# Fillers and a key product for both halves of the partitions in a first attention, the last products split over two banks

### What does this kernel compute?

```python
# x: (8, 1024, 256); first a causal attention with one head of 64, then two layers of window attention and gated FFN
q, k, v = x @ wq + bq, x @ wk + bk, x @ wv + bv            # 256 -> 64
w = softmax(q @ k.T / 8 + causal_mask)
x = layernorm(x + (w @ v) @ wo + bo)
y = x
for l in range(2):                                          # 8 heads of 64, windows of 128
    q, k, v = split(shift_token(y) @ wqkv[l])               # 256 -> 3 * 512
    q, k = rotary_xpos(l2norm(q) * q_scale[l], l2norm(k) * k_scale[l])   # l2norm: t / clip(norm, 1e-12)
    y = y + local_attention(q, k, v) @ wo[l]                # this window and the one before
    a, g = split(layernorm(shift_token(y)) @ w1[l] + b1[l]) # 256 -> 2 * 682
    y = y + (a * gelu(g)) @ w2[l] + b2[l]
out = layernorm(x + y)
```

### What does the change do?

- 14 calls of two 128x128 products of zeros stand in TensorE's order, among the first attention's work, the first four ahead of everything else.
- The first attention's keys are made by a product of their own, whose weights hold wk twice, so that k stands in both halves of the partitions; q has a product of its own into the other bank. One copy each of k high and k low takes the place of two.
- Rows that were broadcast by the DMA (value and output bias, b2, table scales) come already repeated from HBM; the q and k biases come with their weights; only the last 128 columns of the causal mask are loaded, the others are set to zero by GpSimd.
- The down-projections of tiles 14 and 15 are interleaved by chunk, into two banks.
- The clip of the norms is a maximum over pairs, with the floor in the second place.
- The orders of all five engines are changed from beginning to end.

```diff
+        def stay_busy(n):
+            if n == 0:
+                pe.wait_ge(s_zeros, 1)
+            for _ in range(2):
+                pe.matmul(py[:, 0:P], zeros[:], zeros[:], start=True, stop=True)
...
-        def project_qk(n):
+        def project_k(n):
+            pe.wait_ge(xT_done, 2 * n + 2)
+            if n == 0:
+                pe.wait_ge(w_in, 16)
+            c = slice(n * 512, (n + 1) * 512)
+            for k in range(KE):
+                ins = pe.matmul(turn[0][:], wqk_s[:, k, D:3 * D], xT[:, k, c], start=k == 0, stop=k == KE - 1)
+            ins.then_inc(p_k, 1)
+        def project_q(n):
...
-                ins = pe.matmul(turn[n][:], wqk_s[:, k], xT[:, k, c], start=k == 0, stop=k == KE - 1)
+                ins = pe.matmul(turn[1][0:D], wqk_s[:, k, 0:D], xT[:, k, c], start=k == 0, stop=k == KE - 1)
...
-        def k_high(n, side):
+        def k_high(n):
+            act.wait_ge(p_k, n + 1)
+            act.activation(k_h[:, n * 512:(n + 1) * 512], turn[0][:], ACT.Identity, bias=bqk_s[:, 1:2]).then_inc(kh_done, 1)
...
-        def k_low(n, side):
+        def k_low(n):
+            dve.wait_ge(kh_done, n + 1)
+            dve.scalar_tensor_tensor(k_l[:, c], turn[0][:], bqk_s[:, 1:2], k_h[:, c].bitcast(F32), ALU.add, ALU.subtract)\
+                .then_inc(kl_done, 1)
...
-            sp.dma_start(bvo_s[:], bvo.partition_broadcast(P)).then_inc(bvo_in, 16)
+            sp.dma_start(bvo_s[:], bvo).then_inc(bvo_in, 16)
-            sp.dma_start(cm[:], cmask).then_inc(cm_in, 16)
+            sp.dma_start(cm[:, S - P:], cmask).then_inc(cm_in, 16)
...
-            dve.tensor_scalar(rt[:, n * H:(n + 1) * H], ss[:, n * H:(n + 1) * H], NORM_FLOOR, None, ALU.max)\
+            dve.tensor_reduce(rt[:, n * H:(n + 1) * H], ss[:, n * H:(n + 1) * H], AX.X, ALU.max)\
...
+        def narrow_last(f):
+            tiles = ((p_mix, 0), (p_val, P))
+            for n in range(HF):
+                pe.wait_ge(dve_gT, f.done(HF + 1, n + 1))
+                for bank, c0 in tiles:
+                    three_pass(pe, bank[:, 0:E], (gT_h[:, n, c0:c0 + P], gT_l[:, n, c0:c0 + P]),
+                               (w2[0][:, n], w2[1][:, n]), n == 0, False)
+            pe.wait_ge(dve_gT, f.done(HF + 1, HF + 1))
+            for bank, c0 in tiles:
+                pe.matmul(bank[:, 0:E], gT_h[:, HF, c0:c0 + P], w2[0][:, HF], start=False, stop=False)
+                pe.matmul(bank[:, 0:E], gT_l[:, HF, c0:c0 + P], w2[0][:, HF], start=False, stop=True).then_inc(pe_w2, 1)
```

The orders at the start of SyncE and TensorE, and at the end of VectorE and TensorE:

```diff
     a.load_x(0)
     a.load_ident()
     a.load_x(1)
-    a.load_wv()
+    a.load_wo()
     a.load_wqk()
     t.load_weights("q", 0, 0)
+    a.load_wv()
+    t.first_row(T(0))
+    a.load_x(3)
+    a.load_cmask()
+    a.load_x(2)
+    a.load_bvo()
+    a.load_tables()
     t.load_weights("k", 0, 0)
-    a.load_cmask()
-    a.load_tables()
-    a.load_bvo()
-    a.load_wo()
...
+    a.stay_busy(0)
+    a.stay_busy(1)
+    a.stay_busy(2)
+    a.stay_busy(3)
     a.turn_x(0)
     a.turn_x(1)
-    a.project_qk(0)
+    a.stay_busy(4)
+    a.stay_busy(5)
+    a.project_q(0)
+    a.project_k(0)
     a.project_v(0)
+    a.stay_busy(6)
     a.scores(0)
...
     t.gated_low(Q(7), 1)
-    t.final(T(11))
+    t.final_statistics(T(12))
...
+    t.final(T(12))
     t.gated(Q(7), 4)
+    t.final_statistics(T(13))
     t.gated(Q(7), 5)
     t.gated_low(Q(7), 4)
     t.gated_low(Q(7), 5)
-    t.final_statistics(T(12))
-    t.final(T(12))
-    t.final_statistics(T(13))
+    t.final(T(13))
     t.x_new(T(14))
-    t.final(T(13))
     t.final_statistics(T(14))
+    t.x_new(T(15))
     t.final(T(14))
-    t.x_new(T(15))
     t.final_statistics(T(15))
     t.final(T(15))
...
     t.widen(Q(7), 5)
+    pe.wait_ge(t_read.dve_oT, 16)
     pe.wait_ge(t_read.dve_x, 14)
-    t.narrow(T(14))
-    pe.wait_ge(t_read.dve_x, 15)
-    t.narrow(T(15))
+    t.narrow_last(Q(7))
```

More of the change, by code:

```diff
@@ L322, in q_low @@
             dve.wait_ge(qh_done, n + 1)
-            dve.scalar_tensor_tensor(q_hl[D:P, c], turn[n][0:D], bqk_s[0:D, 0:1],
+            dve.scalar_tensor_tensor(q_hl[D:P, c], turn[1][0:D], bqk_s[0:D, 0:1],
                                      q_hl[0:D, c].bitcast(F32), ALU.add, ALU.subtract).then_inc(ql_done, 1)
-        def k_low(n, side):
+        def k_low(n):
             c = slice(n * 512, (n + 1) * 512)
[L328 to L331, removed]
+            dve.wait_ge(kh_done, n + 1)
+            dve.scalar_tensor_tensor(k_l[:, c], turn[0][:], bqk_s[:, 1:2], k_h[:, c].bitcast(F32), ALU.add, ALU.subtract)\
+                .then_inc(kl_done, 1)
         def v_out(n):
@@ L1095, in x_new @@
                 dve.wait_ge(pool_res, e.done(1, 1 - LAYER))
-            dve.tensor_tensor(x_new_rows[:, e.window], p_mix[:, 0:E], x_new_rows[:, e.window], ALU.add).then_inc(dve_x, 1)
+            bank = p_val if e.g == TILES - 1 else p_mix
+            dve.tensor_tensor(x_new_rows[:, e.window], bank[:, 0:E], x_new_rows[:, e.window], ALU.add).then_inc(dve_x, 1)
         def final_statistics(e):
@@ L2012, in order_on_vector @@
     a.scale_wq()
-    a.k_low(0, 0)
-    a.k_low(0, 1)
     a.q_low(0)
+    t.weights_low("q", 0, 0)
+    a.k_low(0)
+    a.v_out(0)
     a.least(0)
     a.least(1)
-    t.weights_low("q", 0, 0)
+    a.least(2)
     a.inverse_sum(0)
-    a.least(2)
-    a.v_out(0)
+    a.least(3)
     a.inverse_sum(1)
-    a.least(3)
+    a.z_out(0)
     a.inverse_sum(2)
-    a.z_out(0)
-    t.weights_low("k", 0, 0)
-    a.inverse_sum(3)
-    a.z_out(1)
-    a.y_sum(0)
-    a.z_out(2)
-    a.statistics(0)
-    a.variance(0)
-    a.y_sum(1)
-    a.statistics(1)
+    a.inverse_sum(3)
+    a.y_sum(0)
+    a.z_out(1)
+    a.statistics(0)
+    a.y_sum(1)
+    a.variance(0)
+    a.statistics(1)
+    a.z_out(2)
+    t.weights_low("k", 0, 0)
     a.y_sum(2)
@@ L2121, in order_on_vector @@
     t.k_sin(T(3), 0)
+    t.least_of(T(1), 7)
     t.k_sin(T(3), 1)
+    t.q_cos(T(3))
     t.k_low(T(2))
+    t.o_low(T(0))
+    t.inverse_sums(T(1), 1)
+    t.x_low(T(4))
+    t.norms(T(3), 1)
+    t.q_low(T(2))
     a.least(6)
-    t.inverse_sums(T(1), 1)
+    t.norms(T(3), 0)
+    t.clip(T(3), 1)
+    t.middle(T(0))
     a.inverse_sum(5)
-    t.q_low(T(2))
-    t.norms(T(3), 1)
-    t.q_cos(T(3))
-    t.clip(T(3), 1)
+    a.inverse_sum(6)
+    a.z_out(5)
+    t.clip(T(3), 0)
     t.least_of(T(2), 0)
@@ L2134, in order_on_vector @@
     t.least_of(T(2), 3)
-    t.x_low(T(4))
     a.least(7)
-    t.norms(T(3), 0)
-    t.o_low(T(0))
-    t.q_low(T(3))
     t.least_of(T(2), 4)
     t.least_of(T(2), 5)
-    t.k_cos(T(4))
-    a.z_out(5)
+    t.least_of(T(2), 6)
+    t.least_of(T(2), 7)
+    a.inverse_sum(7)
+    a.y_sum(5)
     t.inverse_sums(T(2), 0)
-    t.middle(T(0))
-    t.least_of(T(2), 6)
-    a.inverse_sum(6)
-    t.clip(T(3), 0)
-    t.k_sin(T(4), 0)
-    t.k_sin(T(4), 1)
-    t.least_of(T(2), 7)
+    a.statistics(5)
@@ L2152, in order_on_vector @@
+    a.variance(5)
+    t.q_low(T(3))
+    t.statistics(T(0))
     t.k_low(T(3))
-    a.inverse_sum(7)
-    t.norms(T(4), 1)
-    a.y_sum(5)
+    a.normed(5)
     t.inverse_sums(T(2), 1)
     t.o_low(T(1))
-    t.clip(T(4), 1)
-    a.statistics(5)
-    t.least_of(T(3), 0)
-    t.least_of(T(3), 1)
-    t.statistics(T(0))
-    t.q_sin(T(4), 0)
-    a.variance(5)
-    t.least_of(T(3), 2)
-    t.least_of(T(3), 3)
-    a.normed(5)
-    t.middle(T(1))
-    t.q_sin(T(4), 1)
-    t.q_cos(T(4))
+    t.q_sin(T(4), 0)
@@ L2171, in order_on_vector @@
+    t.k_cos(T(4))
+    t.least_of(T(3), 0)
+    t.q_sin(T(4), 1)
+    t.k_sin(T(4), 0)
+    t.middle(T(1))
+    t.k_sin(T(4), 1)
+    t.least_of(T(3), 1)
+    t.least_of(T(3), 2)
+    t.q_cos(T(4))
+    t.least_of(T(3), 3)
+    t.norms(T(4), 1)
+    t.norms(T(4), 0)
+    t.clip(T(4), 1)
+    a.z_out(6)
     t.x_low(T(5))
-    t.norms(T(4), 0)
     t.least_of(T(3), 4)
-    a.z_out(6)
     t.least_of(T(3), 5)
+    a.y_sum(6)
+    t.least_of(T(3), 6)
     t.statistics(T(1))
-    t.least_of(T(3), 6)
@@ L2178, in order_on_vector @@
-    a.y_sum(6)
+    a.statistics(6)
+    a.variance(6)
+    t.least_of(T(3), 7)
     t.inverse_sums(T(3), 0)
-    a.statistics(6)
+    t.q_sin(T(5), 0)
+    t.q_sin(T(5), 1)
+    a.normed(6)
     a.z_out(7)
-    a.variance(6)
     t.clip(T(4), 0)
-    t.least_of(T(3), 7)
-    t.norms(T(5), 1)
-    a.normed(6)
+    t.q_cos(T(5))
+    a.y_sum(7)
     t.k_cos(T(5))
     t.inverse_sums(T(3), 1)
+    t.k_low(T(4))
     t.k_sin(T(5), 0)
-    t.k_low(T(4))
+    t.k_sin(T(5), 1)
+    a.statistics(7)
+    t.x_low(T(6))
@@ L2191, in order_on_vector @@
     t.q_low(T(4))
-    t.clip(T(5), 1)
-    t.k_sin(T(5), 1)
-    a.y_sum(7)
-    t.q_sin(T(5), 0)
-    a.statistics(7)
+    t.o_low(T(2))
+    t.norms(T(5), 1)
+    t.norms(T(5), 0)
     t.least_of(T(4), 0)
     t.least_of(T(4), 1)
+    a.variance(7)
+    t.middle(T(2))
     t.least_of(T(4), 2)
     t.least_of(T(4), 3)
-    a.variance(7)
-    t.x_low(T(6))
+    t.clip(T(5), 1)
     a.normed(7)
-    t.q_sin(T(5), 1)
-    t.o_low(T(2))
+    t.normed(T(0))
+    t.q_sin(T(6), 0)
```

(169 more changed lines are left out.)

1526 lines of the change are left out of this document (745 added, 781 removed).

### What did one profiled run look like?

One profiled execution on the slowest core, in us unless ns is written; L12 is line 12 of the kernel. 1 busy time (PEld: TensorE's weight loads), 2 busy tenths in 40 slices (PEclk: granted clock), 3 DMA queues, 4 the chain that ended last, 5 costly groups with the idle time before them and its releaser, 6 DMA issues.

```text
span 369.9 us, 8281 instructions; the slowest of 8 cores (361.8 to 369.9 us)
## 1 busy us (share of the span) xinstructions
PE 335.7 (91%) x2724; PEld 290.0 (78%) x2724; DVE 289.3 (78%) x824; ACT 284.1 (77%) x666; POOL 269.0 (73%) x282
## 2 busy tenths in 40 slices
PE   2788899899999999999999999899799999999873
PEld 1556687688887988988898789788688799999772
DVE  0368999888899988878979977985597977866464
ACT  2456567997878998998889989895999999853350
POOL 0077879899999898889767878696798868723313
PEclk9859999999999999999999999999899999999998
DMA  6970106002021058100030010007111210000001
GB/s 165 272 220 3 28 3 184 2 2 66 10 82 41 2 149 218 29 0 8 3 94 2 0 31 3 7 7 215 35 57 33 64 25 15 11 21 24 16 14 57
DMA packets 13246, 20.50 MB, mean 55 GB/s; under 512 B 2466, under 2 KB 7956, under 8 KB 13076
## 3 DMA queue, kind: packets, MB, share of 16 engines
q1 hardware_dynamic: 13204, 19.98, 19.8%
HBM read 13.68 MB, written 1.05 MB: 40 GB/s over the span
## 4 chain that ended last, share of the span: by engine, by line
PE 44%; DVE 16%; ACT 15%; issue 9%; DMA 9%; SPq 3%; POOL 2%; DVEq 1%; ACTq 0%; POOLq 0%
PE p_pair L156 8%; PE p_pair L158 6%; PE p_pair L157 6%; ACT prob L862 4%; DMA w_as_it_came<-in_w_all 4%; PE p_values L1201 4%; DMA a_bvo<-in_bvo 3%; PE p_mixed L156 3%; PE p_mixed L157 3%; PE p_mixed L158 3%; DVE prob L1015 2%; PE p_values L445 2%; PE p_turn L1182 2%; DMA x_mid_and_shifted<-x_mid_and_shifted 1%; PE p_turn L1162 1%
## 5 line engine op out<-in xcount | busy, mean ns | idle before, releaser
L862 ACT ACTIVATE prob<-prob,least 128x256 f32<-128x256 f32 (+1 forms) x128 | 62.4, 490 | 2.7 <-DVE least L1015 2.2
L1015 DVE CUSTOM_DVE_ANT_0 prob<-p_pair,mask,inv_norm 128x256 f32<-128x256 f32 (+1 forms) x128 | 55.2, 457 | 7.4 <-PE p_turn L1182 5.9
L730 POOL TENSOR_TENSOR inv_norm<-norm_clipped,minus_half 128x8 f32<-128x8 f32 x32 | 53.2, 1661 | 10.5 <-DVE norm_clipped L991 9.9
L156 PE MATMUL p_pair<-hT_h,w_h 128*128 128x256 f32 (+1 forms) x176 | 51.8, 294 | 3.0 <-DVE hT_l L1071 1.6
L158 PE MATMUL p_pair<-hT_h,w_l 128*128 128x256 f32 (+1 forms) x176 | 49.7, 282 | 0.0
L157 PE MATMUL p_pair<-hT_l,w_h 128*128 128x256 f32 (+1 forms) x176 | 49.6, 282 | 0.0
L156 PE MATMUL p_pair<-wqkv_h,xT_h 128*128 128x512 f32 x96 | 41.2, 429 | 5.8 <-DVE gated L1080 1.7
L157 PE MATMUL p_pair<-wqkv_l,xT_h 128*128 128x512 f32 x96 | 37.9, 395 | 0.0
L158 PE MATMUL p_pair<-wqkv_h,xT_l 128*128 128x512 f32 x96 | 37.8, 393 | 0.0
L156 PEld LDWEIGHTS p_pair<-hT_h,w_h 128*128 128x128 f32 (+1 forms) x176 | 33.2, 189 | 4.2 <-issue 2.0
L157 PEld LDWEIGHTS p_pair<-hT_l,w_h 128*128 128x128 f32 (+1 forms) x176 | 33.3, 189 | 0.1
(11 more groups left out here) (161 smaller groups left out, 1167.0 us busy)
## 6 DMA issues: line engine op xcount, KB each, us to landing
v_prev_first<-v_own_first SPq DMA_DIRECT2D x32, 128.0 KB, 2.5
wqkv_as_it_came<-in_w_all SPq DMA_DIRECT2D x6, 512.0 KB, 8.3
w_as_it_came<-in_w_all SPq DMA_DIRECT2D x4, 704.0 KB, 6.9
w_as_it_came<-in_w_all SPq DMA_DIRECT2D x2, 640.0 KB, 3.9
x_rows<-in_x SPq DMA_DIRECT2D x4, 256.0 KB, 9.3
rope_tab<-in_tab_base SPq DMA_DIRECT2D x1, 1024.0 KB, 10.1
wo_as_it_came<-in_w_all SPq DMA_DIRECT2D x2, 512.0 KB, 8.4
rope_tab<-in_tab_base SPq DMA_DIRECT2D x2, 512.0 KB, 4.5
```

What stands on the lines that cost most here:

```text
L156: pe.matmul(out, lh, rh, start=start, stop=False)
L730: pool.tensor_tensor(r[:, t.slot(2), heads], rt[:, heads], half[:, heads], ALU.pow).then_inc(pool_r[n], 1)
L862: act.activation(prob[:, h, cols], prob[:, h, cols], ACT.Exp, bias=least[:, h:h + 1], scale=-1.0, accum_out=rsum[:, h:h + 1]).then_inc(act ...
L1015: dve.tensor_tensor_reduce(prob[:, h, cols], p_score[h % 2][:, c0 + cols.start:c0 + cols.stop], mask[:, a.slot(2), cols], r[:, a.slot(2), ...
```

### How long did it take before?

| what | value |
|---|---|
| median of 3 runs | 373.96 us (373.36 to 374.93) |
| the profiled execution | 371.67 us |
| span of its slowest core in the profile | 369.9 us (cores: 361.8 to 369.9) |
| granted TensorE clock, the eight cores | 0.973 to 0.993 |
| busy: PE, DVE, ACT, POOL | 335.7, 289.3, 284.1, 269.0 us |
| DMA | 20.50 MB, mean 55 GB/s |

### What was expected?

The prediction took TensorE to bound the middle of the span, with priced terms at the two ends: -3 -1 +1 +1 -3 -1 = -6 us, so 368 us, range 362 to 375 us.

### Faster or slower?

The kernel now needs 4.4% less time.

| | before | after |
|---|---|---|
| median | 374.44 us (373.36 to 385.07, 4 runs) | 357.67 us (356.87 to 358.02, 4 runs) |
| ratio | | 0.9558, 95% interval 0.9526 to 0.9591 |
| profiled execution | 371.67 us | 356.87 us |
| span of the slowest core | 369.9 us | 355.1 us |
| cores | 361.8 to 369.9 us | 351.2 to 355.1 us |

The change is faster by 16.5 us (4.42% of 374.1 us). Forecast were 6 us and a range of 362 to 375 us; the direction held, the size did not. (A program on 8 cores has executions in which the cores of one die are slower; the median of before counts one of them, 385.07 us, and every ratio here, the mean of 374.1 us and all comparisons leave them out.)

What follows compares the result with a forecast made beforehand.

Steps and rivals of the forecast that it cites:

- clock kept up by fillers: Start, 10 to 30 us: fillers occupy TensorE's waits for the identity and first weights, keeping the clock up; 3 us less.
- value bias: Start: the bias of the values is issued after less data and ends its own wait of 1.1 us; 1 us less.
- doubled products: Start: doubled products add about 3.9 us of TensorE work but save narrow ScalarE and VectorE copies; 1 us more net.
- fillers among real work: Start: fillers that fall among real TensorE work cost 1 us more.
- end: Last tiles: products interleaved in two banks and two statistics rounds moved ahead start the last normalisation near 364.3; 3 us less.
- orders: Issue orders of all engines between the ends: unpriced, 1 us less counted for weights and tables that come in earlier.

### Why was the prediction right in direction and wrong in size?

The forecast was 6 us off 374 us, as -3 (clock kept up by fillers), -1 (value bias), +1 (doubled products), +1 (fillers among real work), -3 (end), -1 (orders). Measured were 16.5 us, ratio 0.9558, and 357.67 us lies below the range of 362 to 375.

**The main cause** is the new issue orders together with the parts that need them; the orders were the step that failed most, priced at 1 us and measured, with the changed loads, at 11.5 us. With an early value bias, the separate key product, the new clip of the norms (`tensor_reduce` over pairs for `tensor_scalar`) and the split end all put into the old kernel, and the other orders left as they were, only 5.0 us were gained (ratio 0.9865, 0.9815 to 0.9915). The other 11.5 us (0.9865 less 0.9558, of 373.0 us; some 2 us either way by the two intervals) came with the new orders of the five engines, the fillers and the changed loads; the fillers do not carry them, since the changed kernel without them took 355.4 and 355.8 us, beside 371.7 us of the kernel before. Averaged over the eight cores, the old orders with the four parts reach the first keys of layer 0 at 36.0 us and the new ones at 31.6, and need 309.6 against 306.3 us from there to the sum of tile 13.

**What the orders did in the middle** can be read from the traces, though no run has it alone. In the old order ScalarE waits for the weights of the up-projections, 1.6 to 6.0 us over the cores before and still 2.1 to 5.2 us with the four parts put in; with the new orders no core waits. The loads themselves are the same, but SyncE issues the first of layer 1's at 230.7 us in place of 249.9 (slowest cores). The cores that waited longest also had the longest middle: 313.7 to 315.3 us where the wait was 5.4 us or more, 310.3 to 311.6 us on the other five. The forecast had one microsecond for weights and tables that come in earlier.

**The parts don't add up.** Inside the new orders they carry much: without the key product the changed kernel lost 7.7 us (ratio 0.9765), with the old clip 4.8 us (0.9686). Alone in the old kernel the key product made it slower (1.0084), and so did the early bias (1.0084).

**The fillers and the clock: wrong, and this was the reasoning that the forecast leaned on.** The step said that the clock had fallen after the waits for the identity and the first weights, and that the fillers occupy those waits and give back 3 us. It named the wrong waits. On core 5 before, TensorE stood 4.3 us for the identity and 1.4 us for the first weights, all before 9.2 us, and the granted clock was 1.00 up to 14 us. It fell only in the next one, 2.1 us for the low half of q, which ended at 16.5 us. The share was misread too: 0.79 and 0.53 over 10 us each mean about 13.6 of the 20 us at 1.2 GHz, not half. The fillers alone gave a ratio of 0.997, with the clock still down on seven of eight cores. They lie ahead of a wait and end before it does: with the fillers in place TensorE still stood 3.0 us for the low half of q and 2.3 us for v on one core. The clock stayed up, with fillers and without, where these two waits are gone: with the new orders the engine waited 1.6 us in all from 8 to 60 us on the slowest core, and at most 2.9 us on the others. The 1 us charged for fillers among real work does not show either: 0.957 without them, 0.9558 with them. The Trainium skill's page "TensorE: Matmul & The Clock Gate", in "What's actually happening", has an idle array at 1.2 GHz and a busy one at 2.4; the trace agrees for the stretches behind q and v, with 0.50 granted after them, and shows no fall behind the 4.3 us at its start.

**The doubled key product: wrong sign.** I charged 1 us for it, since it adds TensorE work (4.2 and 3.9 us of records for q and k, where one group had 5.4). I set its price against the average copy it saves, not against the wait it fills. With one product and double copies, TensorE stood 2.6 us for the low half of k and 2.6 us for VectorE's first `k_sin`, and ran at 1.2 GHz behind both; with that one product the changed kernel was 7.7 us slower. Work on the engine that would wait was nearly free here, and it took one copy of the keys from each of the two engines that TensorE waits for.

**The value bias: seen, but mis-sized by looking at one core.** The step took 1.1 us from core 5. Over the cores this wait was 0 to 4.5 us, and the core with 4.5 us reached the first keys of layer 0 at 38.4 us, one without it at 33.0. Nor did it go by itself: with the bias loaded early and nothing else changed, VectorE made the low half of q 2.6 to 5.7 us later, behind ScalarE's work on the query weights, and the kernel was slower (1.0084).

**The clip: not priced at all.** It is 32 operations of 8 elements per partition, so I passed it over, though the trace has its durations: 151 ns at least and 1,249 at most on core 5. With the old clip put back, the changed kernel was 4.8 us slower. Here is one of the long ones in the kernel before, VectorE's timeline and then GpSimd's, same core:

```profile
267.98 1.00 DVE L991 TENSOR_SCALAR norm_clipped<-norms_sq 128x8 f32<-128x8 f32 x1
```

```profile
267.58 1.37 POOL L752 TENSOR_TENSOR prob<-prob,rinv 128x512 f32<-128x512 f32 x1
```

The clip ends at 268.98 us, and GpSimd's operation, which had begun earlier, at 268.95. Twelve of the 32 took over 0.3 us on this core, and eleven of them end within 0.04 us of a GpSimd operation that had begun earlier. As a maximum over pairs it never took more than 172 ns on any core. The Trainium skill's page "SBUF — State Buffer", in "Who interferes with whom", says that a `tensor_scalar` of VectorE can enter a mode in which it needs the port pair shared with GpSimd, and is then fully blocked until the other is done, while `tensor_reduce` on this chip never contends. These durations agree with both halves; the ports themselves stand in no row.

**The end: right, in its steps too.** I had 3 us from two banks, interleaved products and two statistics rounds moved ahead. Measured were 3.1 us (18.5 to 15.4 us from the sum of tile 13 to the end), and 2.8 us by the ratio when it was added to the fillers. Counted from that sum, the last product started 3.9 us earlier and the last normalisation 3.1 us; the forecast had the products end near 360.5 and the last normalisation near 364.3 us, which on this count came out at 360.5 and 364.3. In the kernel before, the last product was over at 364.4 us and VectorE added it only from 365.26, behind the normalisation of tile 14; how much the banks and how much VectorE's order give was not run apart.

**The orders: one microsecond as a guess.** The spans held a hint that the forecast did not use: the same program took 361.8 us on one core and 369.9 on another, and the cores differ where engines wait for loads, for the value bias in the start and for the up-projections' weights in the middle. After the change the cores lie within 3.9 us.

Left open: the new orders were not run by themselves without the key product and the clip, nor their start apart from their middle, nor apart from the changed loads. So how the 11.5 us divide is read from the marks of single traces, not from a run: on the slowest cores 4.1 us before the first keys, 4.6 us between the marks and 0.2 us behind them. These are 8.9 us and not 11.5, at least in part since the traced execution of the old orders with the four parts (365.8 us) was the fastest of its four, the slowest of which took 370.3. Whether the shorter mask load and the rows that come already repeated matter was not tried; they are loads of the start, and the up-projections' weights are loaded as before.

### What carries over to other kernels?

Look at every core before sizing a wait: a load that lands in time on one core and 4 us late on another sets the time of the slowest, and a span that differs by 8 us between equal cores is itself the row to explain. Look for such loads in the middle as well as in the start. Treat a stretch of waits as one chain: removing one of them moved the wait to the next operand (copies, then value bias, then output bias) with no gain or a loss, and the start became shorter only with the new orders, where all three were gone. And read the maximum beside the median of a tiny operation; one whose longest record was eight times its shortest was waiting here for something that its own engine's row doesn't name.

### What was not expected of the hardware?

- A wait of TensorE of 1.8 us for the low half of q, with 0.4 us of work from 14 to 16 us, was followed by 3.4 us at 1.2 GHz; where a second wait (4.5 us for v) fell into the slow stretch, the engine stayed at 1.2 GHz from about 15 to 32 us, and the first keys of layer 0 came 5.4 us later. On another core a wait of 4.3 us at the very start had no such fall behind it.
- 14 fillers (56 records, 10.4 us of modelled busy time) changed neither the clock of the start nor the time by an amount that these runs show: ratio 0.997 (0.9939 to 1.0001) when added to the old kernel, 0.957 against 0.9558 when taken from the new one.
- An operation of VectorE on 8 elements per partition took up to 1.25 us beside a running GpSimd operation; replaced by a `tensor_reduce` over twice the elements, at most 0.17 us.
- The loads of the up-projections' weights kept ScalarE waiting 1.6 us in all on one core and 6.0 us on another, in the same execution of the same program.
